# Routing in seven pieces inside the attention steps, and the shared down products behind the experts

### Which function is being tuned?

```python
def _L0_ffn_ref(x, norm_w, router_w, w1, w2, sg, su, sd):   # 32 experts, top 4, width 128; 1024 tokens
    residual = x
    flat = _rmsnorm(x, norm_w).reshape(-1, H)
    scores = softmax(flat @ router_w.T)
    topk_w, topk_ids = lax.top_k(scores, K)
    topk_w = topk_w / sum(topk_w)
    sort_idx = argsort(topk_ids.reshape(-1))
    xs = take(flat, sort_idx // K)
    g, u = split(ragged_dot(xs, w1, group_sizes))
    ys = ragged_dot(silu(g) * u, w2, group_sizes)
    routed = sum over k of (ys back in token order * topk_w)
    shared = silu(flat @ sg) * (flat @ su) @ sd
    return residual + routed + shared
x = layernorm(x + attn(x)); x = layernorm(x + xattn(x, ctx, pos)); x = layernorm(x + ffn(x))
```

### What does the change do?

The diff.

Routing goes in seven pieces, two tiles and then single ones. Its stages stand one attention step closer together, and `add_y` and `place_rows` go ahead of the step's scores on DVE. The ranks start from each expert's first row, added by a matmul, so `place_rows` is two operations; two casts are gone. POOL's factors and sends stand in one fixed list. The products of the shared expert stand in another order behind the steps, and its four down products stand behind the last expert. `shared_T` lies where the sent rows of tiles 0 and 1 were, so it waits for their sends (`first_sent`).

```diff
-        copied = [region_v[:, i * WE:(i + 1) * WE] for i in range(RING)]
+        copied = [region_v[:, 2 * TOP * ROW + i * WE:][:, 0:WE] for i in range(RING)]
-        shared_T = region_w[:, 0:2048].rearrange("p (c t) -> p c t", c=KC)
+        shared_T = region_v[:, 0:KC * T].rearrange("p (c t) -> p c t", c=KC)
...
-        PIECES = [(0, 1), (2, 3), (4, 5), (6,), (7,)]
+        PIECES = [(0, 1), (2,), (3,), (4,), (5,), (6,), (7,)]
-        AT = dict(inverse=after_tile(0), spread=after_tile(1), y=after_piece(2), gains=after_piece(2), norm=after_piece(3),
-                  turned=after_piece(4), scored=after_piece(4), ranked=after_piece(5), place=after_piece(5), sends=after_piece(6))
+        AT = dict(inverse=after_tile(0), spread=after_tile(1), y=after_piece(1), add=after_piece(2), norm=after_piece(2),
+                  turned=after_piece(2), scored=after_piece(3), route=after_piece(3), ranked=after_piece(4), place=after_piece(5))
...
# SP
-            sp.wait_ge(sorted_written, 16 * TT * TOP)
+            sp.wait_ge(first_sent, 16 * 2 * TOP)
+            sp.wait_ge(sorted_written, 16 * (TT - 2) * TOP)
# PE, ranks
-                ins = mm(rank, before[:, :], chosen[:, tiles_of_piece(i), :].rearrange("p t e -> p (t e)"), start=True,
+                mm(rank.rearrange("p (t e) -> p t e", e=E), ones_b[0:1, :], row_of_expert[:, :].unsqueeze(1).to_broadcast([1, n, E]),
+                   start=True, stop=False)
+                ins = mm(rank, before[:, :], chosen[:, tiles_of_piece(i), :].rearrange("p t e -> p (t e)"), start=False,
# PE, in a step: S, then scored, ranked, values, spread, T, projected, turned
+                for i in due("scored", s):
+                    scored(i)
+                for i in due("ranked", s):
+                    ranked(i)
                 if s >= PV_LAG:
                     values(s - PV_LAG)
...
                 for i in due("y", s):
                     projected(i)
-                for i in due("scored", s):
-                    scored(i)
+                for i in due("turned", s):
+                    turned(i)
# PE, behind the steps
-            spread_inverse(7)
-            shared_up(0, ("g",))
-            projected(4)
-            turned(3)
-            ranked(2)
-            shared_up(0, ("u",))
-            scored(3)
-            shared_up(1, ("g",))
-            turned(4)
-            ranked(3)
-            shared_up(1, ("u",))
-            scored(4)
-            shared_up(2, ("g",))
-            ranked(4)
...
-            shared_up(2, ("u",)), shared_up(3)
...
-            shared_down(0)
+            scored(5)
+            spread_inverse(7)
...
+            projected(6)
+            shared_up(0, ("g",))
+            ranked(5)
+            shared_up(0, ("u",))
+            turned(6)
+            scored(6)
+            shared_up(1, ("g",))
+            ranked(6)
+            shared_up(1, ("u",))
+            tile_counts()
+            shared_up(2), shared_up(3, ("g",))
+            tables()
+            shared_up(3, ("u",))
# PE, behind the experts
+            for i in range(PR):
+                shared_down(i)
# DVE
             def place_rows(i):
-                link(v.tensor_tensor(place[:, tiles, :], place[:, tiles, :], expert_row[:, :].unsqueeze(1).to_broadcast([P, n, E]),
-                                     ALU.add))
...
-                link(v.tensor_reduce(row_f[:, tiles, :], picked[:, tiles], AX, ALU.add))
-                v.tensor_copy(row_i[:, tiles, :], row_f[:, tiles, :]).then_inc(rows_ready, 1)
+                    v.tensor_reduce(row_i[:, tiles, :], picked[:, tiles], AX, ALU.add).then_inc(rows_ready, 1)
...
             for s in range(STEPS):
+                for i in due("add", s):
+                    add_y(i)
+                for i in due("place", s):
+                    place_rows(i), sum_weights(i)
                 if s < B:
...
+            place_rows(4), sum_weights(4)
             divided(7)
-            norm_h(3)
-            add_y(4)
-            place_rows(2), sum_weights(2)
-            norm_h(4)
-            route(3)
-            place_rows(3)
+            route(5)
+            add_y(6)
+            place_rows(5), sum_weights(5)
+            norm_h(6)
+            route(6)
+            place_rows(6), sum_weights(6)
# POOL
-            for s in range(STEPS):
-                for i in due("gains", s):
-                    gains(i), number_rows(i)
-                for i in due("sends", s):
-                    for n in range(2 * TOP if i == 0 else 4):
-                        send_row(i, n)
-            for n in range(4, 2 * TOP):
-                send_row(1, n)
-            gains(4), number_rows(4)
...
+            factors(0), factors(1)
+            send_rows(0, 0, 3)
+            factors(2)
+            send_rows(0, 3, 8), send_rows(1, 0, 1)
+            factors(3)
+            send_rows(1, 1, 4), send_rows(2, 0, 3)
+            factors(4)
+            send_rows(2, 3, 4), send_rows(3, 0, 4)
+            factors(5)
+            send_rows(4, 0, 2)
+            factors(6)
+            send_rows(4, 2, 4), send_rows(5, 0, 4), send_rows(6, 0, 4)
```

More of the change, by code:

```diff
@@ L311, in decoder_layer @@
                 group(("S", s), "V", 0, RT)
+            for i in due("scored", s):
+                group(("r", i), "A", 4)
+            for i in due("ranked", s):
+                group(("rank", i), "A", 5)
             if s > PV_LAG and s % 2 == 1:
@@ L324, in decoder_layer @@
                 group(("y", i), "V", idle_sum(s))
-            for i in due("scored", s):
-                group(("r", i), "A", idle_sum(s))
+            for i in due("turned", s):
+                group(("hT", i), "A", idle_sum(s))
+        group(("r", 5), "A", 4)
         group(("inv", 7), "V", 7)
+        group(("y", 6), None, 7)
         group(("g", 0), "A", 0)
-        group(("y", 4), None, 7)
-        group(("hT", 3), "A", 6)
-        group(("rank", 2), "A", 5)
+        group(("rank", 5), "A", 5)
         group(("u", 0), None, 1)
-        group(("r", 3), "A", 4)
+        group(("hT", 6), "A", 6)
+        group(("r", 6), "A", 4)
         group(("g", 1), "A", 2)
-        group(("hT", 4), "A", 6)
-        group(("rank", 3), "A", 5)
+        group(("rank", 6), "A", 5)
         group(("u", 1), None, 3)
-        group(("r", 4), "A", 4)
+        group(("total", 0), None, 4)
         group(("g", 2), "A", 0)
-        group(("rank", 4), "A", 5)
-        group(("total", 0), None, 4)
         group(("u", 2), None, 1)
         group(("g", 3), "A", 2)
+        group(("tables", 0), None, 5)
         group(("u", 3), None, 3)
[L346 to L351, removed]
+        for i in range(PR):
+            group(("sd", i), None, i)
+        DRAINS["V"] += [("y", 6), ("total", 0), ("u", 0), ("u", 1), ("tables", 0), ("u", 2), ("u", 3)]
         DRAINS["V"] += [("sd", i) for i in range(PR)]
+        DRAINS["A"] = [key for key in DRAINS["A"] if key[0] != "g"] + [("g", n) for n in range(4)]
         FULL = {key: i + 1 for i, key in enumerate(GROUPS)}
@@ L697, in _, with tile_counts, tables @@
             pe.wait_ge(ld_sh, 48)
+            scored(5)
             spread_inverse(7)
-            shared_up(0, ("g",))
-            projected(4)
-            turned(3)
-            ranked(2)
-            shared_up(0, ("u",))
-            scored(3)
-            shared_up(1, ("g",))
-            turned(4)
-            ranked(3)
-            shared_up(1, ("u",))
-            scored(4)
-            shared_up(2, ("g",))
-            ranked(4)
[L713 to L716, removed]
-            shared_up(2, ("u",)), shared_up(3)
+            def tile_counts():
+                acquire(pe, ("total", 0))
+                for t in range(TT):
+                    ins = mm(ps(("total", 0))[:, 0:E], ones_b[:, :], chosen[:, t, :], start=(t == 0), stop=(t == TT - 1))
+                complete(ins, ("total", 0))
+            def tables():
+                pe.wait_ge(table_ready, 1)
+                acquire(pe, ("tables", 0))
+                complete(mm(ps(("tables", 0))[:, 0:3 * DYN], ones_n[:, :], spread.rearrange("p i n -> p (i n)"), start=True, stop=True),
+                         ("tables", 0))
             def shared_down(i):
-                pe.wait_ge(*READ[("u", 2 * (i // 2) + 1)])
+                if i == 0:
+                    for n in range(4):
+                        pe.wait_ge(*READ[("u", n)])
                 acquire(pe, ("sd", i))
@@ L780, in _ @@
             pe.wait_ge(ld_late, 3 * 16 * (KC + 1))
-            for key in (("tables", 0), ("u", 3), ("sd", 3)):
+            for key in (("tables", 0), ("u", 3)):
                 pe.wait_ge(*READ[key])
@@ L800, in _ @@
                 for k in range(2):
-                    ins = mm(bank[t % 2][:, 0:D], ident[:, :], y4[t][:, k, :], start=(k == 0), stop=(k == 1))
+                    ins = mm(bank[4 + t % 2][:, 0:D], ident[:, :], y4[t][:, k, :], start=(k == 0), stop=(k == 1))
                 ins.then_inc(sum_ready, 1)
@@ L961, in place_rows @@
```

(70 more changed lines are left out.)

33 lines of the change are left out of this document (9 added, 24 removed).

### What does the profiler show before the change?

The page is one execution under the profiler, slowest core; times in us unless marked ns, Lnnn a source line. Parts: engine busy times, 40 slices in busy tenths (PEclk is TensorE's granted clock), DMA queues, the critical chain, the costliest instruction groups (busy, mean ns, idle before and its releaser), DMA issues.

```text
span 307.8 us, 7737 instructions
## 1 busy us (share of the span) xinstructions
PE 255.4 (83%) x2687; PEld 170.6 (55%) x2687; DVE 191.7 (62%) x544; ACT 138.2 (45%) x335; POOL 128.2 (42%) x184
## 2 busy tenths in 40 slices
PE   4799998939999899879999289999999997980840
PEld 4654487827887787756547145555555554530520
DVE  2699358747888797954578115555557775660790
ACT  2413169585664756844652044444444443410031
POOL 8900004490002017357577303555555553552690
PEclk9999999997999999996999869999999999995895
DMA  7999996500000002474232243444444432204941
GB/s 227 331 346 348 351 208 97 167 1 4 2 4 2 2 5 69 142 259 131 96 107 95 86 103 112 131 117 127 124 122 118 121 104 72 77 28 137 347 163 51
DMA packets 37664, 39.53 MB, mean 128 GB/s; under 512 B 5331, under 2 KB 35455, under 8 KB 37632
## 3 DMA queue, kind: packets, MB, share of 16 engines
q1 hardware_dynamic: 33792, 30.66, 35.4%
q0 software_dynamic: 3840, 8.43, 7.6%
HBM read 27.49 MB, written 13.68 MB: 134 GB/s over the span
## 4 chain that ended last, share of the span: by engine, by line
PE 49%; DVE 20%; SPq 8%; DMA 6%; issue 6%; ACT 4%; POOL 4%; POOLq 0%; DVEq 0%
PE psum L758 10%; PE psum L774 6%; PE psum L519 6%; PE psum L743 4%; DVE region_w L985 4%; DVE negmax L981 4%; POOL sorted_rows L1376 3%; PE psum L662 3%; PE psum L567 2%; PE psum L694 2%; SPq L431 2%; SPq L397 2%; SPq L443 2%; DMA region_q<-in_ctx_dram 2%; SPq L444 2%
## 5 line engine op out<-in xcount | busy, mean ns | idle before, releaser
L1404 POOL DMA_INDIRECT routed_rows<-region_w,dest x48 | 47.7, 993 | 58.9 <-DVE region_w L1079 58.3
L758 PE MATMUL psum<-big,region_q 128*64 x192 | 50.3, 385 | 0.0
L1265 ACT ACTIVATE region_q<-psum,nw 128x128 f32<-128x128 f32 x96 | 30.1, 364 | 22.2 <-PE psum L743 18.9
L1376 POOL DMA_INDIRECT sorted_rows<-region_v,row_i x32 | 31.6, 987 | 9.8 <-issue 7.8
L758 PEld LDWEIGHTS psum<-big,region_q 128*64 128x64 f32 x192 | 26.4, 139 | 14.5 <-issue 1.2
L760 PE MATMUL psum<-big,region_q 128*64 128x256 f32 x128 | 33.9, 388 | 0.0
L1269 ACT ACTIVATE region_q<-psum 128x128 f32<-128x128 f32 x48 | 13.4, 278 | 44.9 <-PE psum L760 44.9
L774 PE MATMUL psum<-big,region_q 128*64 x96 | 31.0, 404 | 0.2 <-DVE region_q L1072 0.2
L1069 DVE TENSOR_TENSOR region_q<-psum,region_q 128x128 f32<-128x128 f32 x48 | 13.9, 289 | 27.3 <-ACT region_q L1269 27.3
L743 PE MATMUL psum<-ident,region_q 128*128 128x128 f32 x96 | 21.8, 310 | 9.4 <-DMA region_q<-sorted_rows 9.4
L1134 ACT ACTIVATE region_w<-psum 128x512 f32<-128x512 f32 x35 | 19.3, 596 | 21.1 <-PE psum L680 18.3
(11 more groups left out here) (209 smaller groups left out, 581.9 us busy)
## 6 DMA issues: line engine op xcount, KB each, us to landing
big<-in_L_ffn_w_dram SPq DMA_DIRECT2D x3, 2560.0 KB, 20.1
region_q<-sorted_rows SPq DMA_DIRECT2D x96, 64.5 KB
big<-routed_rows SPq DMA_DIRECT2D x8, 512.0 KB, 8.2
big<-in_L_ffn_w_dram SPq DMA_DIRECT2D x3, 768.0 KB, 8.0
sorted_rows<-fill SPq DMA_DIRECT2D x1, 2064.0 KB, 27.0
big<-in_L_ffn_w_dram SPq DMA_DIRECT2D x3, 512.0 KB, 6.2
res<-in_x_dram SPq DMA_DIRECT2D x2, 512.0 KB, 4.4
out_dram<-res SPq DMA_DIRECT2D x8, 128.0 KB, 1.7
```

The costliest lines, as they stand in the source:

```text
L758: mm(bank[2 + i % 2][0:HT, 0:GU], xe_T[i % 2][:, c, 0:HT], big[:, c * GU:][:, bass.ds(at, GU)], start=(c == 0), stop=(c == KC - 1), tile_p ...
L1265: ins = a.activation(xe_T[i % 2][:, c, :], bank[i % 2][:, c * P:(c + 1) * P], ACT.Copy, scale=nw[:, c:c + 1])
L1376: g.indirect_dma_start(sorted_rows[:, :], bass.IndirectOffsetOnAxis(ap=row_i[:, t, k:k + 1], axis=0), send[:, t, k, :], None).then_inc(sor ...
L1404: g.indirect_dma_start(routed_rows[:, :], bass.IndirectOffsetOnAxis(ap=dest[:, i:i + 1], axis=0), y_e[i], None, bounds_check=last_row, oob ...
```

### How fast was the old version?

| | before |
|---|---|
| time, median of 3 | 312.78 us (310.26 to 313.19) |
| profiled execution, its own time | 310.07 us |
| its span | 307.8 us |
| busy PE, DVE, ACT, POOL | 255.4, 191.7, 138.2, 128.2 us |
| indirect sends of sorted rows (line 1376), 32 | 31.6 us busy, 987 ns each |

### Faster or slower?

New time over old: 1.0137, so slower.

| | before | after |
|---|---|---|
| time, median of 4 | 312.47 us (310.26 to 313.19) | 316.73 us (314.16 to 317.98) |
| profiled execution, its own time | 310.07 us | 317.81 us |
| its span | 307.8 us | 316.1 us |
| busy PE, DVE, ACT, POOL | 255.4, 191.7, 138.2, 128.2 us | 265.8, 192.6, 137.1, 130.7 us |

The ratio after to before is 1.0137, with a 95% interval of 1.0069 to 1.0204: the changed kernel is slower, by 4.3 us in the medians.

What follows compares the result with a forecast made beforehand. The prediction took the hand-over from attention to the experts, through POOL's indirect sends, as the bound; the first read moving from 174.4 to 167 us gains 7.4 us: 312.8 - 7.4 = 305.4 us, range 300.5 to 310.

Steps and rivals of the forecast that it cites:

- That the run of sends holds the experts, and that earlier sends shorten it: Hand-over from attention to experts: first sends start near 106 us, leaving about twelve at attention's end, where 20 were left.
- About 3 us of later attention, ending near 140 us: Attention steps: 0.8 us per former pair on DVE, some PE waiting and routing pulled in, together about 3 us.
- 16 us from the end of attention to the last row numbers: Behind attention: from its end, about 140 us, 16 us allowed to the last tile's row numbers, at 156 us.
- 11 us from there to the first read: Behind the last row numbers at 156 us: tables at 165 us, SP's number loads, first read at about 167 us.
- That the tables and not the sends would end last: Ahead of the first read: last four sends land at 163.5 us, tables come at 165 us.
- The shared down products cost nothing behind the experts: Between last expert and routed rows' landing: about 4.4 us of products while PE is idle, so no cost.
- The way to the other side: Steps waiting on PE's transposes and POOL's factors grow 0.8 us over ten steps, giving 313 us; slower had chance 0.05.

### Why was the prediction wrong?

The main cause of the loss is that the stages of routing stand closer together, by one attention step (the transposes by two), in the orders that go with it. The operations of an engine stand in one list, a wait holds all that stands behind it, and each stage now asks for what another engine makes in the same step or just ahead; the steps from the scores of step 6 to those of step 15 took 50.46 us instead of 42.30 us, the last step 12.35 instead of 8.67 us. With the old distances and orders and five pieces put back, and POOL's list, the folded ranks and the shared down products left as changed, these were 41.33 and 9.22 us and the kernel took 313.2 us, a ratio of 0.9934 to before (0.9858 to 1.001). With the closer stages and the changed orders, but five pieces, it took 322.68 us and those steps 49.79 us. Of these, the steps up to 11 ran at full clock in both and took 27.40 against 22.79 us, a loss of 4.6 us that neither the clock nor the number of pieces explains. Distance and order were moved together, so what DVE's addition of the projection and its row numbers cost by standing ahead of the scores is not told apart from the distance (with the addition ahead, it was 11.25 us from the scores of step 6 to those of step 8, before 9.31). Seven pieces at the old distance weren't tried.

- **That the run of sends holds the experts, and that earlier sends shorten it: right in kind.** Ten sends stood behind the last row numbers before and four after, and from these numbers to the last send's start it was 5.0 us instead of 12.5 us. The part behind attention shrank from 37.25 to 30.61 us, by 6.6 us; by the prediction's own figures it was to shrink by about 10 us. The first send started at 113.75 us (116.60 before), not near 106 us. Attention's later end outweighed it.
- **About 3 us of later attention, ending near 140 us: this is the step that failed.** The last reciprocal moved from 137.15 to 153.23 us. Of these 16.1 us, 4.2 lie ahead of step 6, where nothing was changed and the granted clock was 0.78 instead of 0.92, 8.2 in the steps, 3.7 in the last step. The charge had counted DVE's added operations, some waiting of PE for the normalised rows, and routing pulled in from behind the loop. DVE was in fact busy 4.1 us more in the steps (40.45 against 36.39 us), but that is not what stretches them: with five pieces it was busy 37.02 us and the steps took 49.79 us. And with PE's waits taken away in all pieces but the first, by data of the tile before, steps 11 to 15 took 18.56 us with the added work on DVE, against 18.84 us before. What was priced too low was the wait in line: PE waited 5.3 us in four waits for rows normalised in the same step, and held the next step's scores and values behind them.
- **No single wait carries it.** With that one wait away steps 11 to 15 took 19.58 us, against 19.79 us, and PE waited 3.3 us for ACT's copy of the transposed rows instead of 0.9 us; with that wait away too these steps took 18.56 us, and the kernel 311.87 us, 1.0073 of before (the changed kernel 1.0137). The steps from 6 to 15 were then still 47.37 us and the last step 11.76 us, against 42.30 and 8.67 us: the larger part of the loss is not assigned to any one wait. Moving the transposes a step later made DVE wait 13.3 us for the router's scores and cost 6.3 us more.
- **The clock takes a part.** In the changed kernel the step from 112.60 to 121.09 us ran at a mean granted clock of 0.60 and took 8.49 us. The same step took 5.63 us at full clock with only the last step's order changed, so some 2.9 of the 8.2 us in the steps are the clock's in this profile. The kernel before, and the one with the old distances, show 1.00 from step 6 to 15. Four more profiles with closer stages and seven pieces have steps of 8.2 to 9.5 us, at 0.59 to 0.79; five pieces with closer stages show 0.92 from step 11 to 15 and 0.70 in the last step.
- **16 us from the end of attention to the last row numbers: right.** 153.23 to 168.82 us is 15.6 us. Two shared products, though, and not one, stand in PE's list between the last tile's projection and its transposes.
- **11 us from there to the first read: mis-sized.** It took 15.0 us, to 183.84 us. The table product stood on PE behind shared products, and these waited 1.94 us for DVE, which stood in the table's own chain, and then ran at the lower level of 1.2 GHz at first (from 175 to 180 us the granted clock was 0.66); SP's eight loads began 2.8 us ahead of the read. That the tables and not the sends would end last was right. With the table product three shared products earlier the part behind attention shrank from 30.61 to 26.10 us, but the time stayed at 315.78 us, as the part behind the first read grew by the same 4.5 us.
- **The shared down products cost nothing behind the experts: right in effect, mis-sized.** They took 7.2 us of PE, not 4.4 (no row shows 4.4 us), from 285.2 us, and ended at 292.4 us, ahead of the routed rows' landing at 293.58 us. From first read to end the kernel took 132.3 us, before 133.4 us.
- **The way to the other side was named, with too little weight.** The prediction named steps that wait on PE's transposes and on POOL's factors and grow by 0.8 us over ten steps, which would give back the whole gain. The steps did grow by 8.2 us, 2.9 of them by the clock. Two parts differ: the wait for POOL's factors does not show in the steps and is one of 1.4 us in the last step, and the growth went past the gain. A slower kernel had been given a chance of 0.05, and the median came out 4.3 us slower.

The view of PE in short stretches shows how the clock fell: us, PE, PEld, DVE, ACT, POOL, granted clock, DMA, GB/s, of the changed kernel.

```profile
108.00:110.00 2.00, 2.00 (x72) 1.63 (x61) 1.93 (x4) 2.00 (x6) 1.27 (x4) 1.00 0.00 0
110.00:112.00 2.00, 0.85 (x15) 0.63 (x18) 1.97 (x6) 1.82 (x4) 0.00 (x0) 1.00 0.00 0
112.00:114.00 2.00, 1.72 (x65) 1.52 (x59) 1.93 (x5) 0.63 (x3) 0.47 (x2) 0.90 0.05 12
114.00:116.00 2.00, 2.00 (x34) 1.83 (x25) 1.06 (x1) 0.00 (x0) 1.70 (x2) 0.50 0.18 66
...
112.60:121.09 8.49, 8.49 (x114) 7.29 (x118) 4.91 (x14) 3.53 (x7) 3.38 (x4) 0.60 0.14 50
```

The step of the last line with only the last step's order changed:

```profile
111.48:117.11 5.63, 5.63 (x128) 4.96 (x130) 4.90 (x13) 2.52 (x5) 3.38 (x4) 1.00 0.18 62
```

From 110 to 112 us PE was busy 0.85 of 2 us, with a wait of 1.15 us for normalised rows in it, and from 114 us the granted clock was 0.50, the level of 1.2 GHz; it stayed there up to 120 us. The Trainium skill, in TensorE: Matmul & The Clock Gate, Part 1, says that the gate passes every pulse or half of them according to how busy PE has been of late, and that an idle PE falls back to the half rate. The level of 0.50 agrees; PE was only partly idle ahead of it, and that this wait brought the fall is not shown. The same wait in later steps was followed by no fall, and which step is hit differs between the runs.

### What carries over to other kernels?

A stage distance in a software pipeline, where each engine works through one list, is slack, and it is paid for once per step when it goes: before tightening it, write down for every operation which engine makes its input and how far ahead, and price the wait together with all that stands behind it in that engine's list. Starting the first sends sooner pays only until the backlog behind the last tile is gone; from there on the last tile's own time counts, and what delays that tile delays the experts. When one wait falls and the time doesn't, look for the next one in the same ring before calling the ring bound by work.

### What did the runs show beyond that?

- Fewer, larger pieces were slower with closer stages (322.68 against 316.73 us), though they have less work on DVE (37.02 against 40.45 us busy from step 6 to 15). Part of that may be the clock, 0.70 against 1.00 in the last step.
- Each of the profiles with closer stages took 6.7 us from the scores of step 6 to those of step 7, where it was 3.7 us before: the first projection is added ahead of the scores of step 7, which were ready, and before it was added behind them. Up to the scores of step 8 it was 11.25 us against 9.31, so 1.9 us of that lasts. The changed kernel's timeline of DVE shows it:

```profile
95.46 0.69 DVE L892 TENSOR_TENSOR res<-psum,res 128x512 f32<-128x512 f32 x1 [2.22 <-PE psum L589]
...
97.14 1.19 DVE L978 TENSOR_REDUCE negmax<-psum 128x16 f32<-128x1024 f32 x1
```

- In the last step the last of the value products started at 152.56 us, 1.46 us behind the others, just when the normalised rows that the next PE instruction waits for came (152.17 us plus 0.41 us). Why it was held isn't shown.
